# Centred rows, separate linear denominators, copies of turned probabilities on VectorE, and a MoE tile in three parts

## The edit

- The norms behind the first layer's cross attention (outx) and feed-forward (ffn) and the second layer's cross attention (outy) no longer write a normalised x. VectorE sums the row while it adds the residual and writes x = 256 r - sum(r), the centred row; the squares give a variance, and rstd is applied later: in the cos and sin tables of linear attention, in the copy of V1, in the quantiser's scale, in the tanh and the product of the MoE, and where x is added as residual. The other three norms keep their form, with epsilon brought in by a second, constant group in the statistics.
- Linear attention's denominator is apart: a product with the lower triangle (kc) gives the running sums of k, VectorE multiplies them by q and sums over each head (den), ScalarE widens the inverses (dw), TensorE turns them (rb), and VectorE multiplies them into the output, which stays turned (ob). The stages to, tp and the ScalarE copies behind them are gone, and a head has 16 columns instead of 32, two heads in 48.
- For the pairs y5, y0 and y3 VectorE makes the copy of the second head's turned probabilities (c).
- The second tile of the MoE is done in three parts (256, 256 and 192 columns), and its down product in three (mda, mdb, md).
- The stages w.0, w.1 and w.2 on TensorE (two 128x128 products each that nothing reads) are gone, and so is an increment of a semaphore behind some waits (passed). The orders of all engines and the banks are new.

```diff
+PW = 3 * D1
-HT0 = 3
 DOWN = (("0",), ("1", "1+"))
-FCS = (HT0 * P, F - HT0 * P)
+MID = (((0, 3 * P), (3 * P, F)), ((0, 2 * P), (2 * P, 4 * P), (4 * P, F)))
+CHUNKS = [(t, c) for t in range(TT) for c in range(len(MID[t]))]
+SG = 3 * P
 BIG = 3.0e38
 NEG = -BIG
 PE_ORDER = """
...
-quant.0@1 p.x7@07 o.x4@2 o.x7@4 tf.0@6 ffn.0@2 outx.1@5 t1.0@4 qkv1.0@1 tq.1@0 quant.1@7 v1.0@0 w.0@7 tf.1@6 tlq.0@3 ffn.1@2 ky.all@1 tlk.0@0
-lin.0@2037 linkv.all@4 t1.1@1 qkv1.1@6 lout.0@0 v1.1@1 to.0@6 w.1@0 tp.0@3 tlk.1@2 tlq.1@7 out1.0@5 vy.all@6 lin.1@3470 ty.0@2 qy.0@2 f.y2@7063
-lout.1@4 f.y0@6532 p.y5@17 to.1@4 p.y4@17 tp.1@6 o.y5@5 out1.1@0 o.y4@5 p.y0@24 p.y1@36 ty.1@2 o.y0@7 o.y1@6 qy.1@5 outy.0@2 w.2@7 f.y1@2715 f.y3@6403
-mx.0@5 p.y3@15 mg.0.0@46 o.y3@5 p.y6@06 p.y7@23 o.y6@6 mg.0.1@74 p.y2@35 mt.0.0@2 o.y7@3 o.y2@6 mt.0.1@40 outy.1@1 mda.0@3 md.0 mx.1@7 mg.1.0@65
-mg.1.1@43 mt.1.0@1 mt.1.1@37 mda.1@04 md.1
...
+quant.0@0 p.x6@75 o.x5@3 o.x6@4 tf.0@6 ffn.0@4 outx.1@7 t1.0@1 qkv1.0@2 tq.1@6 quant.1@0 v1.0@1 ky.all@7 tf.1@3 tlq.0@4 ffn.1@1 tlk.0@6 kc.0@1 t1.1@3
+lin.0@6450 qkv1.1@3 rb.0@5 lout.0@4 vy.all@0 out1.0@5 v1.1@6 tlk.1@2 tlq.1@5 kc.1@7 linkv.all@0 ty.0@3 lin.1@2156 qy.0@3 rb.1@7 f.y2@2401 lout.1@3
+f.y0@7205 p.y4@41 out1.1@3 p.y5@42 o.y4@1 p.y0@17 o.y5@5 p.y1@37 ty.1@6 o.y0@3 o.y1@0 qy.1@1 outy.0@3 f.y1@7205 f.y3@1463 mx.0@0 p.y3@65 mg.0.0@30
+o.y3@2 p.y7@14 p.y2@27 mg.0.1@61 o.y7@2 p.y6@34 mt.0.0@0 o.y2@3 o.y6@2 mt.0.1@65 outy.1@1 mda.0@7 mx.1@5 md.0 mg.1.0@63 mg.1.1@01 mg.1.2@65 mt.1.0@2
+mt.1.1@3 mt.1.2@01 mda.1@45 mdb.1 md.1
...
 DVE_ORDER = """
...
+n.x5 s.x6 m.x4 m.x5 n.x6 outx.0 m.x6 o.x7 o.x4 quant.0 o.x5 o.x6 ffn.0 outx.1 qkv1.0 quant.1 f1.0 tlq.0 ffn.1 den.0 lin.0 qkv1.1 ob.0 ky.all f1.1
+out1.0 tlq.1 ny.0 den.1 linkv.all lin.1 s.y4 s.y5 ob.1 s.y0 s.y1 c.y5 o.y4 out1.1 c.y0 ny.1 o.y5 o.y0 o.y1 outy.0 s.y3 s.y7 s.y2 s.y6 c.y3 mg.0.0 o.y3
+o.y7 mg.0.1 o.y2 o.y6 mt.0.1 outy.1 md.0 mg.1.0 mz.0 mg.1.1 mg.1.2 mt.1.2 md.1 mz.1
...
-NORM = {"nx": "out0", "nq": "outx", "n1": "ffn", "ny": "out1", "nz": "outy", "mz": "md"}
+CENTRED = ("outx", "ffn", "outy")
+NORM = {"nx": "out0", "ny": "out1", "mz": "md"}
+NORMED_BY = {"tx": "nx", "tq": "outx", "t1": "ffn", "ty": "ny", "mx": "outy"}
+SHARED = {pair for stage, pair in UNROLLED["dve"] if stage == "c"}
...
-                        passed(pool)
-                        link(nc.gpsimd.tensor_scalar(var_e[:, t:t + 1], mv[:, t, 1:2], EPS, None, ALU.add), 0)
-                        nc.gpsimd.tensor_tensor(rstd[:, t:t + 1], var_e[:, t:t + 1], half_neg[:, 0:1], ALU.pow).then_inc(ln_rstd, 1)
+                        var = var_e[:, t:t + 1] if kind in CENTRED else mv[:, t, 1:2]
+                        rs = rstd[:, t:t + 1]
+                        nc.gpsimd.tensor_tensor(rs, var, half_neg[:, 0:1], ALU.pow).then_inc(ln_rstd, 1)
+                        if kind in CENTRED:
+                            pool.wait_ge(ln_rstd, rstd_of(stage))
+                        if kind == "outx":
+                            nc.gpsimd.tensor_scalar(least_scale[:, t:t + 1], var, rs, 1e-5, ALU.mult, ALU.mult).then_inc(least_scale_ready, 1)
+                        if kind == "ffn":
+                            if t == 0:
+                                pool.wait_ge(late_in, 16)
+                            nc.gpsimd.tensor_scalar(rope1[:, t, :, :], rope1[:, t, :, :], rs, 1.0, ALU.mult, ALU.mult).then_inc(rope1_scaled, 1)
+                        if kind == "outy":
+                            nc.gpsimd.tensor_scalar(half_rstd[:, t:t + 1], rs, 0.5, 1.0, ALU.mult, ALU.mult)
+                            nc.gpsimd.tensor_scalar(half_rstd2[:, t:t + 1], rs, rs, 0.5, ALU.mult, ALU.mult).then_inc(moe_scales, 1)
...
-                        for i, u in enumerate(heads(pair)):
+                        for i, u in enumerate(heads(pair)[:1] if pair in SHARED else heads(pair)):
...
-                        copy_out(kind, part, V1[:, int(part), :, 0:D1], D, "p (a d) -> p a d", a=H)
+                        t = int(part)
+                        act.wait_ge(ln_rstd, rstd_of(f"ffn.{t}"))
+                        b, done = filled(act, kind, part)
+                        nc.scalar.activation(V1[:, t, :, :].rearrange("p m (s d) -> p m s d", s=3)[:, :, 0::2, :],
+                                             b[:, 0:D].rearrange("p (m s d) -> p m s d", m=HP, s=2), ACT.Copy, scale=rstd[:, t:t + 1]).then_inc(done, 1)
...
-                    if kind == "lout":
-                        copy_out(kind, part, oTr[int(part)], 512, "p (m n) -> p m n", m=4)
-                    if kind == "tp":
-                        turned(kind, part, oTT[int(part)])
+                    if kind == "dw":
+
+                        t = int(part)
+                        act.wait_ge(den_ready, t + 1)
+                        nc.scalar.activation(den_wide[t].rearrange("p (h d) -> p h d", h=H), rden1[:, t, 2, :, None].broadcast_to([P, H, D1]),
+                                             ACT.Copy).then_inc(den_widened, 1)
+                    if kind == "rb":
+                        turned(kind, part, den_inv[int(part)])
...
-                        link(nc.vector.bn_stats(stats[:, t, :], r[:, t, :]), i, alone=True)
+                        dve.wait_ge(no_counts, 2 * (TT + 1))
+                        link(nc.vector.bn_stats(stats[:, t, 0:6], r[:, t, :]), i)
                         nc.vector.bn_aggr(mv[:, t, :], stats[:, t, :]).then_inc(ln_stats, 1)
+
+                    def centred(t):
+
+                        nc.vector.tensor_scalar(x[:, t, :], r[:, t, :], float(D), total[:, t:t + 1], ALU.mult, ALU.subtract).then_inc(x_ready, 1)
+                        dve.wait_ge(x_ready, normed(stage))
+                        nc.vector.tensor_tensor_reduce(r[:, t, :], x[:, t, :], x[:, t, :], 1.0 / D, D * D * EPS, ALU.mult, ALU.add,
+                                                       var_e[:, t:t + 1]).then_inc(ln_stats, 1)
...
+                    if stage == "c":
+                        att, k = pair
+                        cols = 3 * P if att == "att0" else 4 * P
+                        b, done = filled(dve, att, ("PT", heads(pair)[1]))
+                        nc.vector.tensor_copy(pt[:, slots(pair)[1], 1, 0:cols], b[:, 0:cols]).then_inc(done, 1)
...
+                    elif kind in ("out1", "md"):
+
+                        t = int(part)
+                        dve.wait_ge(ln_rstd, rstd_of(f"ffn.{t}" if kind == "out1" else f"outy.{t}"))
+                        b, done = filled(dve, kind, part)
+                        nc.vector.scalar_tensor_tensor(out=r[:, t, :], in0=x[:, t, :], scalar=rstd[:, t:t + 1], in1=b[:, 0:D],
+                                                       op0=ALU.mult, op1=ALU.add).then_inc(done, 1)
+                        emptied(dve, kind, part)
+                        statistics(0, t)
+                    elif kind == "outx":
+
+                        t = int(part)
+                        b, done = filled(dve, kind, part)
+                        dve.wait_ge(xb_ready, t + 1)
+                        added = nc.vector.tensor_tensor_reduce(r[:, t, :], b[:, 0:D], xb[:, t, :], 1.0, 0.0, ALU.add, ALU.add, total[:, t:t + 1])
+                        added.then_inc(done, 1)
+                        emptied(dve, kind, part)
+                        centred(t)
...
-                        link(nc.vector.tensor_tensor(r[:, t, :], r[:, t, :], x[:, t, :], ALU.add), 0)
-                        statistics(1, t)
+                        link(nc.vector.scalar_tensor_tensor(out=r[:, t, :], in0=x[:, t, :], scalar=rstd[:, t:t + 1], in1=r[:, t, :],
+                                                            op0=ALU.mult, op1=ALU.add, accum_out=total[:, t:t + 1]), 0)
+                        centred(t)
...
-                    if kind == "to":
-                        normalised(o_tok[int(part)], int(part), 1e-6)
+                    if kind == "den":
+
+                        t = int(part)
+                        sums, guarded, inverse = [rden1[:, t, i, :] for i in range(3)]
+                        b, done = filled(dve, "kc", part)
+                        nc.vector.tensor_tensor(qk_sum[t], b[:, 0:D], qkf[:, t, 0:D], ALU.mult).then_inc(done, 1)
+                        emptied(dve, "kc", part)
+                        link(nc.vector.tensor_reduce(sums, qk_sum[t].rearrange("p (h d) -> p h d", h=H), AX.X, ALU.add), 0)
+                        link(nc.vector.tensor_scalar(guarded, sums, 1e-6, None, ALU.max), 1)
+                        nc.vector.reciprocal(inverse, guarded).then_inc(den_ready, 1)
+                    if kind == "ob":
+
+                        t = int(part)
+                        b, done = filled(dve, "lout", part)
+                        emptied(dve, "rb", part)
+                        nc.vector.tensor_tensor(oTT[t], b[:, 0:KT * P].rearrange("p (k n) -> p k n", k=KT), den_inv[t], ALU.mult).then_inc(done, 1)
...
-                        for m in range(4):
-                            kt, mi = divmod(m, 2)
```

(48 more changed lines are left out.)

## The program it belongs to

```python
x = layernorm(x + local_attention(x, W_qkv, W_out))            # 16 heads of 64, window 128
x = layernorm(x + cross_attention(x, ctx, Wq, Wk, Wv, Wo))     # 16 heads of 64
x = layernorm(x + quantised_ffn(x, weight))                    # below
x = layernorm(x + linear_attention(x, w_qkv, w_out))           # below
x = layernorm(x + masked_cross_attention(x, ctx, Wq, Wk, Wv))  # 16 heads of 16
x = layernorm(x + moe(x, w1, w3, w2))                          # 8 experts, 32 tokens each

def layernorm(x):
    m, v = mean(x), var(x)
    return (x - m) / sqrt(v + 1e-5)

def quantised_ffn(x, w):
    xh = x @ hadamard
    scale = max(max(abs(xh)), 1e-5) / 7           # of each row
    xq = clip(round(xh / scale), -8, 7) * scale
    return xq @ ternary(w).T

def linear_attention(x, w_qkv, w_out):            # causal
    q, k, v = split(x @ w_qkv)
    q, k = elu(rope(q) * 0.5) + 1, elu(rope(k) * 0.5) + 1
    kv_t, ks_t = cumsum(outer(k, v)), cumsum(k)
    return (q_t @ kv_t / max(q_t . ks_t, 1e-6)) @ w_out

def moe(x, w1, w3, w2):                           # F = 704
    return (silu(x @ w1) * (x @ w3)) @ w2
```

## The kernel as it stood

| | |
|---|---|
| time, median of 2 runs | 214.1 us (213.17 to 215.03) |
| the profiled execution's own time | 194.11 us |
| its span, slowest core | 192.2 us (cores 188.9 to 192.2) |
| TensorE busy | 171.7 us (89%) |
| VectorE busy | 116.2 us (60%) |
| ScalarE busy | 93.2 us (48%) |
| GpSimd busy | 56.1 us (29%) |
| chain that ended last | PE 71%, DVE 10%, ACT 6%, DMA 4%, issue 4%, POOL 3% |

### One profiled run, no edit

One profiled execution on the slowest core, in us unless ns is written; L12 is line 12 of the kernel. 1 busy time (PEld: TensorE's weight loads), 2 busy tenths in 40 slices (PEclk: granted clock), 3 DMA queues, 4 the chain that ended last, 5 costly groups with the idle time before them and its releaser, 6 DMA issues.

```text
span 192.2 us, 4310 instructions; the slowest of 8 cores (188.9 to 192.2 us)
## 1 busy us (share of the span) xinstructions
PE 171.7 (89%) x1568; PEld 129.3 (67%) x1568; DVE 116.2 (60%) x372; ACT 93.2 (48%) x274; POOL 56.1 (29%) x83
## 2 busy tenths in 40 slices
PE   7798999999999999999999978789689969997990
PEld 7577788778868797788978646456456725663460
DVE  0068879796722359494866568976687287246233
ACT  2044677685730128898935013131399626960210
POOL 5056655596500404273652110101100120001101
PEclk9999999999999999999999999999999996999997
DMA  5999999999400095004900059900316993009301
GB/s 141 206 339 343 301 344 325 333 327 305 167 3 0 4 265 200 0 3 121 317 32 0 0 155 297 311 5 0 100 69 186 272 308 155 3 6 340 138 3 55
DMA packets 8613, 31.13 MB, mean 162 GB/s; under 512 B 912, under 2 KB 2320, under 8 KB 7952
## 3 DMA queue, kind: packets, MB, share of 16 engines
q1 hardware_dynamic: 8592, 30.85, 50.4%
HBM read 30.59 MB, written 0.26 MB: 160 GB/s over the span
## 4 chain that ended last, share of the span: by engine, by line
PE 71%; DVE 10%; ACT 6%; DMA 4%; issue 4%; POOL 3%; SPq 1%; POOLq 0%; DVEq 0%; ACTq 0%
PE bank L1093 33%; PE bank L1232 9%; PE bank L1376 5%; DMA lin_area<-in_rope_mask 4%; PE bank L1190 4%; ACT p_area L736 3%; PE bank L1261 3%; PE bank L1210 3%; PE bank L1255 3%; PE bank L1100 3%; PE bank L1411 2%; PE bank L1247 2%; PE bank L1201 2%; POOL t_area L619 1%; DVE lin_area L1042 1%
## 5 line engine op out<-in xcount | busy, mean ns | idle before, releaser
L627 POOL TENSOR_SCALAR p_area<-p_area,rowinv 128x128 f32<-128x128 f32 (+1 forms) x32 | 25.1, 798 | 22.9 <-DVE rowinv L936 22.9
L656 POOL TENSOR_SCALAR var_e<-mv 128x1 f32<-128x1 f32 x12 | 2.8, 234 | 90.8 <-DVE mv L846 81.4
L747 ACT ACTIVATE pt_area<-bank 128x512 f32<-128x512 f32 (+1 forms) x48 | 23.8, 570 | 6.1 <-PE bank L1232 6.0
L1232 PE MATMUL bank<-ident_s,p_area 128*128 128x128 f32 x176 | 23.7, 283 | 0.3 <-ACT p_area L736 0.3
L1093 PE MATMUL bank<-xT,w_area 128*128 128x256 f32 (+1 forms) x128 | 22.7, 330 | 1.4 <-DMA w_area<-in_wqkv 1.4
L1232 PEld LDWEIGHTS bank<-ident_s,p_area 128*128 128x128 f32 x176 | 20.1, 144 | 4.3 <-issue 1.8
L1093 PEld LDWEIGHTS bank<-xT,w_area 128*128 128x128 f32 x128 | 19.5, 192 | 4.7 <-DMA w_area<-in_wqkv 1.8
L672 ACT ACTIVATE xT<-bank 128x256 f32<-128x256 f32 x10 | 3.8, 384 | 30.8 <-PE bank L1100 30.7
L732 ACT ACTIVATE p_area<-p_area,negmax 128x128 f32<-128x128 f32 (+1 forms) x32 | 14.1, 448 | 7.4 <-DVE negmax L924 7.4
L734 ACT ACTIVATE p_area<-bank,negmax 128x256 f32<-128x256 f32 x32 | 14.7, 483 | 4.5 <-DVE negmax L909 4.5
L736 ACT ACTIVATE p_area<-p_area,negmax 128x256 f32<-128x256 f32 x32 | 13.5, 501 | 5.9 <-DVE negmax L924 5.9
(11 more groups left out here) (164 smaller groups left out, 338.8 us busy)
## 6 DMA issues: line engine op xcount, KB each, us to landing
w_area<-in_w SPq DMA_DIRECT2D x9, 704.0 KB, 8.1
w_area<-in_w SPq DMA_DIRECT2D x6, 768.0 KB, 10.3
lin_area<-in_w SPq DMA_DIRECT2D x5, 704.0 KB, 10.9
w_area<-in_wqkv SPq DMA_DIRECT2D x8, 256.0 KB, 7.7
qk_area<-in_w SPq DMA_DIRECT2D x2, 704.0 KB, 12.1
w_area<-in_wqkv SPq DMA_DIRECT2D x2, 512.0 KB, 9.2
w_area<-in_wk SPq DMA_DIRECT2D x1, 1024.0 KB, 12.1
w_area<-in_wv SPq DMA_DIRECT2D x1, 1024.0 KB, 15.3
```

What stands on the lines that cost most here:

```text
L627: last = nc.gpsimd.tensor_scalar(p_ring[:, p, i, 0, 0:keys], p_ring[:, p, i, 0, 0:keys], rowinv[:, c, i, 0:1], None, ALU.mult)
L747: nc.scalar.activation(pt[:, slot, i, 0:cols], b[:, 0:cols], ACT.Copy).then_inc(done, 1)
L1232: last = tr(b[:, tok(col)], p_ring[:, slot, i, s, tok(kb)], ident[:, :])
```

## Measured

Run time went down by 3.3%.

| | before | after |
|---|---|---|
| time, median, runs side by side | 194.5 us | 187.4 us |
| ratio after/before | | 0.967, 95% interval 0.9635 to 0.9702 |
| span of the profiled execution, slowest core | 192.2 us | 186.3 us (cores 181.1 to 186.3) |
| TensorE / VectorE / ScalarE busy | 171.7 / 116.2 / 93.2 us | 168.7 / 120.9 / 92.7 us |

Both executions behind the 214.1 us ahead of the prediction, four of the ten behind the 194.5 us and three of those of the changed kernel had some cores held at a lower clock; the ratio compares the others, whose medians are 193.6 and 187.3 us. The change made the kernel 3.3% faster, about 6.4 us.

A forecast was written before the change was run, and what follows sets the result against it. TensorE, nearly gapless to about 100 us, then stops for short chains in the last 90 us. Savings of 3.5, 1.5, 1 and 1.1 us make 7.1 of 192.2, or 7.9 of 214.1; about 1 given back: 207 us, range 187 to 212.

The forecast's parts named there:

- The level: Whole kernel: time forecast from the timed 214.1 us, giving 207 us; 187 us if timed at the profiled execution's lower level.
- The likeliest case: Whole kernel: 207 us, with a chance of 0.76 for faster by over 2%.
- the 1 us given back: Whole kernel: about 1 us returned for VectorE's added work and for the granted clock without fillers.
- the last norm: Ahead of the last MoE tile: 1.95 us leaves its chain, one of six sharing a charged 3.5 us.
- The denominator's term: Linear attention: one multiplication replaces turned outputs, one turn and two ScalarE copies go; 1.5 us over two tiles.
- The norms' term: Three centred norms: 1.95 us leaves each of six chains, 3.5 us charged of 11.7 as TensorE fills part today.
- The three-part MoE: Second MoE tile's end: two of six row blocks behind the last turn instead of three, saving 1.1 us.
- The copies: ScalarE's exponentials hold TensorE for 3.3 us; three copies moved to VectorE give 1 us.
- its rival: Last 90 us: granted clock falls, some 10 us of matmul work doubles, 217 us; slower by over 2%: 0.07.

## Afterwards

### Why the prediction was right in its gain and wrong in its level and its parts

**The level, the step that failed.** The prediction took 7.9 us off 214.1 us, gave 1 us back and said 207 us, with a mention that at the level of the profiled execution it would be 187 us. It was 187.4 us. The profiled execution of the same kernel had taken 194.1 us, and beside the changed kernel it took 193.6 us. The likeliest case should have been worked out from the execution whose trace carried the sum. (The 187 us leaves out the 1 us given back; with it the sum comes to 188.0 us.) The gain itself, 6.1 us forecast net of what was given back, was 6.4 us in the time, 3.3%. That the two are so near is luck in good part: of the terms of the sum one was a third of the measured size, one had no effect, and part of what was put down to the centred rows came with epsilon in the statistics.

**The main cause.** The largest single source of the 3.3% is linear attention's denominator taken out of its output. With the denominator put back alone, and everything else as changed, the median core took 190.3 us with the new order of stages and 189.45 us with the old order in that stretch, against 182.85 us as changed and 190.3 us before: 6.6 to 7.45 us more, where the whole change had gained 7.45 us (the median core is the median span of the cores at a mean granted clock over 0.955). Among cores without a fall of the clock ahead of the last few us (a mean granted clock over 0.9915) it was 187.2 us in the old order, against 182.3 us as changed and 189.6 us before: 4.9 us of 7.3 us, where the norms cost 1.9 us at most and the copies 1.25 us. The output no longer goes turn, copy, division, turn, copy before the product with w_out; one multiplication stands there, and the sums for it are formed while other work goes on. The chain reached into two stretches: linear attention (26.60 to 24.10 us) and the scores behind it (15.36 to 13.55 us, and 15.38 us with the denominator put back). The cost of putting it back is not its share of the gain, though: by the whole change those two stretches became 4.3 us shorter, of some 6.2 us over all stretches, and the norms and the copies act there too. The rest of the cost is waiting, and falls of the clock, that the kernel before did not have there.

**What came with none of the four parts.** With all four parts put back (normalised rows, the denominator as a column, ScalarE's copies, the MoE in two parts) four stretches outside linear attention were still 2.8 us shorter than in the kernel before. The norms in them have epsilon in the statistics, so that GpSimd's add is gone: from the start of the statistics to the end of x such a norm took 1.75 us instead of 2.37 us. The prediction put this down to the centred rows, as part of their 1.95 us each, and left out the last norm, where the end became 0.6 us shorter. How much of the 2.8 us is the add, the increments behind waits or the new orders, no run shows.

**The denominator's term, mis-sized.** The prediction allowed it 1.5 us over both tiles, from the 1.4 us between the turn and the divided row. To put it back cost 5.8 us in the new order, in the one profiled core whose clock did not fall, and 4.9 us in the old one, the median of 28 such cores; falls of the clock behind the longer waits were the rest. The prediction counted the stages that vanish and not what their waits do to a fixed order: while VectorE divides, its later stages move too, and TensorE stands behind them, 1.9 us at one turn in the new order.

**The norms' term, right in size for another reason.** The prediction charged 3.5 us for six shorter chains, spread over them. With the norms put back alone the kernel took 186.4 us in the median core, 3.55 us more; but 2.15 us of that went away with products in the wait that kept the clock up (184.25 us), so it was the clock. Between cores without a fall the waiting was 1.9 us at most, 0.4 us of it the products' own, and nearly all in one place, the turn of tile 1's x behind the feed-forward (1.88 us of wait). The norms behind the first cross attention brought nothing, since TensorE had other work there: the stretch took 39.94 us with centred rows and 39.96 us with normalised ones.

**The last norm, given back.** The prediction counted the full 1.95 us of this norm into its sum before its discount. From the turned outputs of tile 1 to the turn of x the change saved 2.2 us, and 1.2 us of it was lost at once, ahead of tile 1's first MoE product. And 0.8 us of the saving is not the centred row's: with normalised rows put back, and the down product ahead of the turn again, the two stretches took 3.68 and 1.00 us, against 4.50 and 1.00 before and 2.29 and 2.19 as changed, so the centred row brought 0.2 us there. TensorE still had 1.6 us of tile 0's down product to do, which had filled the norm's wait before; and now the product waits for the last expert's up weights, whose load is issued only when tile 0's MoE products have been read. Without that load the median core took 0.7 us less (0.4 us between cores without a fall of the clock), and tile 1's first MoE product started 1.93 us behind the turn in every core instead of up to 3.63 us. The faster chain ran into a load that nobody had had to wait for.

**The three-part MoE, wrong.** The prediction read the 3.24 us row as the last three of six row blocks and took a third off. The row has 96 matmuls, which is all six blocks: in both kernels the whole down product stands behind the last turn in TensorE's order. It took 3.2 us and 96 matmuls after the change as well. With normalised rows, tile 1's MoE from its first product to the end took 13.52 us in three parts and 13.56 us in two. The term was 1.1 us and the effect none; the 0.6 us that the end did become shorter was there with two parts as well (7.44 us against 8.05); the last norm has lost GpSimd's add of epsilon, which is the likely cause.

**The copies, right.** 1 us was forecast for three copies moved to VectorE. With them back on ScalarE the median core took 1.2 us more.

**The clock.** The prediction gave back 1 us for it and for VectorE's added work, and took as its rival that the clock falls in an emptier stretch without fillers, so that 10 us of work takes twice as long. Nothing of that size came: from 104 to 148 us the changed kernel's granted clock was 1.00 in all cores. But in five of its eight profiled cores it fell to 0.50 for some 3 us right behind that, after a wait of 1.24 us, which cost 1.35 us; the slowest core was one of them. Four of the eight cores of the kernel before had one such fall too, so little of the difference between the kernels is the clock: it is 7.45 us over all cores and 7.3 us over those without a fall. The fillers had no part in the time of the kernel before, which without them took 0.997 of it. The rival's mechanism is real, though. In the four kernels with the norms or the denominator put back and no products in the wait the clock went to 0.50 within linear attention in 31 of the 32 profiled cores, behind waits of 0.96 to 2.83 us, and it held behind the 1.22 us wait of the kernel before without fillers. The Trainium skill's page "TensorE: Matmul & The Clock Gate" says in its Part 1, under "What's actually happening", that the clock has only two settings, full and half; the windows here agree, with 1.00 and 0.50 and mixtures only in windows that hold a change.

**The parts don't add.** Put back one at a time the denominator, the norms and the copies cost 7.45 (or 6.6), 3.55 and 1.2 us, more than the gain of 7.45 us. And with all of them put back under the new orders the kernel took 192.2 us in the median core, 1.9 us slower than before. The likely reason is that each order is made for its chains: a chain made longer by itself makes waits that its order doesn't fill, and those waits also bring the clock down. How the 7.45 us would divide with the best order for each mixture stays open; one other order was tried, for the denominator alone.

### What to carry to other kernels

Where an engine works through a fixed order, ask of each shortened chain what else stood in its wait and what it will wait for next: the norms behind cross attention gave nothing where TensorE had other work, and the last norm kept 1.0 of 2.2 us because a down product and a late load took the wait's place. A chain of small turns, copies and divisions can cost far more than its own microseconds when it shares engines with the work behind it (here 4.9 us where 1.5 us were counted), so take out the whole chain rather than speed up its links. When a part is put back to measure it, read the granted clock beside the time, compare cores without a fall with one another, put all parts back once to see what gain is left that none of them explains, and count the instructions of a row before dividing it.

### What the runs showed of the hardware

- The granted clock fell behind waits that are shorter than one would think of as idle: 1.24, 1.45, 1.47 and 1.88 us were followed by some 3 to 7 us at 0.50, and a wait of 1.22 us was not. The wait alone does not tell it. Behind the 1.24 us wait the clock fell in five cores of the changed kernel and held in three; behind the 1.47 us wait, with the denominator put back, it fell in four cores and held in four; and with the denominator put back in the old order it fell in five cores behind two waits of 1.10 and 0.96 us with 0.4 us of work between them. One fall cost 1.35 to 1.4 us in the attention stretches.
- The same stretch repeats to 0.02 us from core to core when the clock holds (24.09 to 24.11 us in all eight cores after the change), so a stretch by stage tells effects of 0.1 us that the time of the slowest core, which moves by 1 us with the loads, does not.
- A load that the profile calls "issue": the idle time of 1.63 us ahead of mg.1.0 had no releaser in the profile, and went away with the load. In the eight cores the load landed 4.2 to 7.1 us after its issue; from the issue to the product were 6.4 us on core 4 and 7.4 us on core 3. The Trainium skill's page "DMA: Bandwidth & Descriptors", in "Anatomy of one DMA — SWDGE (gpsimd) path", gives for a DMA issued on GpSimd's path about 2.0 us plus the bytes over 436 GB/s; for 720,896 bytes that would be 3.7 us, an estimate by that page. This load goes on SyncE's queue, with two more issued 0.7 and 1.1 us behind it, and took longer; the measurement decides. Which of the two made it longer no run shows.
